# Transposed maxima inside step 5 of an attention unit, a third score bank closed for four scores, and a reordered tail

## What was changed

It lets the plan of the score banks close `ps_m` for four scores around each of its other uses, and waits in `transpose_o` and `transpose_max` for the last exponential that read it. The transposed maxima move into the middle of step 5, and VectorE takes both of its copies of them ahead of the two maxima of that step. Lone steps take the heads in the order 2, 0, 3, 1. The last projection uses `ps_m` and `ps_o` in place of `ps_b`, and the transpose, copies and products behind attention change their order. The last block's second product, residual and store go in halves, and VectorE takes half of the first block's first normalization.

```diff
 ORDER = (2, 3, 0, 1)
+LONE_ORDER = (2, 0, 3, 1)
 PROJ_STEPS = (1, 2, 4, 5, 6, 8, 9)
...
+def step_order(u, s):
+    return LONE_ORDER if u == LAST or u == LAST - 1 and s >= STEPS - LEAD else ORDER
 def third_blocked(u, s, k):
+    i = GH * s + k
     if u == LAST and s >= XT_STEP - 1:
         return True
-    return s in (O_STEP, M_STEP) or (s in (O_STEP + 1, M_STEP + 1) and k < 2)
+    return (u > 0 and GH * O_STEP + 2 <= i < GH * O_STEP + 6) or (u < LAST and GH * M_STEP - 1 <= i < GH * M_STEP + 3)
...
-    plan, used = {}, [0, 0, 0]
+    plan, free, used, opened = {}, {}, [0, 0, 0], None
     for u in range(2 * GROUPS):
...
             for k in range(GH):
+                i = GH * s + k
+                if u > 0 and i == GH * O_STEP + 4:
+                    free["outputs", u], opened = used[2], "outputs"
+                if u < LAST and i == GH * M_STEP + 2:
+                    free["maxima", u], opened = used[2], "maxima"
                 banks = [0, 1] if third_blocked(u, s, k) else [0, 1, 2]
-                bank = min(banks, key=lambda i: used[i])
-                plan[u, s, k] = bank, used[bank]
-                used[bank] = GH * (STEPS * u + s) + k + 1
-    return plan
+                bank = min(banks, key=lambda b: used[b])
+                plan[u, s, k] = bank, used[bank], opened if bank == 2 else None
+                if bank == 2:
+                    opened = None
+                used[bank] = GH * STEPS * u + i + 1
+    return plan, free
...
         def attT_bank(n):
-            return ps_a[1][:, n % 2, :] if n < NBLK - 1 else ps_b[0][:, :]
+            return ps_a[1][:, n % 2, :] if n < NBLK - 1 else ps_m[:, :]
         def proj_bank(n):
-            return ps_a[0][:, n % 2, :] if n < NBLK - 1 else ps_b[1][:, :]
+            return ps_a[0][:, n % 2, :] if n < NBLK - 1 else ps_o[:, :]
...
         ln2_ready = sem("ln2_ready")
+        other_half_ready = sem("other_half_ready")
         xn_ready = sem("xn_ready")
...
-        scores = plan_scores()
+        scores, third_free = plan_scores()
...
-            for n in range(NBLK):
-                sp.wait_ge(res_done, NBLK + n + 1)
-                sp.dma_start(out_t[:, BT * n:BT * (n + 1), :],
-                             x[:, BT * n:BT * (n + 1), :]).then_inc(out_stored, 16)
-            sp.wait_ge(out_stored, 16 * NBLK)
+            spans = [(BT * n, BT * (n + 1)) for n in range(NBLK - 1)]
+            spans += [(TILES - BT, TILES - BT // 2), (TILES - BT // 2, TILES)]
+            for i, (lo, hi) in enumerate(spans):
+                sp.wait_ge(res_done, NBLK + i + 1)
+                sp.dma_start(out_t[:, lo:hi, :], x[:, lo:hi, :]).then_inc(out_stored, 16)
+            sp.wait_ge(out_stored, 16 * len(spans))
...
-            def norm_block(n, dst, ready):
-                for j in range(BT):
+            def norm_block(n, dst, ready, tiles=BT):
+                for j in range(tiles):
                     t = BT * n + j
...
                     pool.wait_ge(xT_done, T_INDEX[1, n - 2] + 1)
-                norm_block(n, xn, ln1_ready)
+                norm_block(n, xn, ln1_ready, BT if n > 0 else BT // 2)
...
                         copy_xT(3, 0)
-                    for k, h in enumerate(ORDER):
+                    for k, h in enumerate(step_order(u, s)):
                         act.wait_ge(s_ready, GH * g + k + 1)
...
                 unit(u, u % 2)
+            copy_xT(3, 1)
             copy_o(2 * GROUPS - 1)
...
                 act.wait_ge(proj_done, NBLK - 2)
-                act.activation(attT[:, 1, :], ps_b[0][:, :], ACT.Identity, bias=b_v[:, 0:1]).then_inc(attT_copied, 1)
-                copy_xT(3, 1)
+                act.activation(attT[:, 1, :], ps_m[:, :], ACT.Identity, bias=b_v[:, 0:1]).then_inc(attT_copied, 1)
                 silu_chunk(NBLK, 2, gate_bank[2])
...
                               ALU.mult).then_inc(weights_ready, 1)
+            dve.wait_ge(rstd_ready, 1)
+            for j in range(BT // 2, BT):
+                ins = dve.tensor_scalar(xn[:, 0, j, :], x[:, j, :], mean[:, j:j + 1], rstd[:, j:j + 1], ALU.add, ALU.mult)
+            ins.then_inc(other_half_ready, 1)
             dve.wait_ge(x_loaded[1], 16)
...
                         v, v_half = (u + 1, 1 - half) if s + LEAD < STEPS else (u + 2, half)
+                        if s == M_STEP and not (last and half == 1):
+                            upper_max(u + 1, g + half, 1 - half)
+                            lower_max(u + 1, 1 - half)
                         if ahead:
                             maxima(v, v_half, (s + LEAD) % STEPS, 0)
-                        if s == M_STEP and not (last and half == 1):
-                            upper_max(u + 1, g + half, 1 - half)
-                        if ahead:
                             maxima(v, v_half, (s + LEAD) % STEPS, 1)
-                        if s == M_STEP and not (last and half == 1):
-                            lower_max(u + 1, 1 - half)
                         if s == O_STEP and not (isinstance(g, int) and u == 0):
...
                 gated(NBLK, 0, 1, up_bank[1])
+                gated(NBLK, 0, 2, up_bank[2])
                 add_projected(NBLK - 1)
                 row_stats(NBLK - 1)
-                gated(NBLK, 0, 2, up_bank[2])
                 dve.wait_ge(stats_done, NBLK)
...
                     norm(n + 2, 2 * NBLK + n + 2, n % 2)
-            residual(2 * NBLK - 1, NBLK - 1)
+            for half, bank in enumerate((ps_o, ps_m)):
+                t = slice(TILES - BT + BT // 2 * half, TILES - BT + BT // 2 * (half + 1))
+                cols = slice(half * BLK // 2, (half + 1) * BLK // 2)
+                rows = x[:, t, :].rearrange("p t d -> p (t d)")
+                dve.wait_ge(down_done, 2 * NBLK + half)
+                dve.scalar_tensor_tensor(rows, bank[:, cols], 0.5, rows, ALU.mult, ALU.add).then_inc(res_done, 1)
...
                 pe.wait_ge((ln1_ready, ln2_ready, xn_ready)[stage - 1], n + 1)
+                if i == 0:
+                    pe.wait_ge(other_half_ready, 1)
                 if i > 0:
...
                 mm.then_inc(down_done, 1)
+            def down_last():
+                pe.wait_ge(hid_done, 2 * CH * NBLK)
+                pe.wait_ge(res_done, 2 * NBLK - 1)
+                for half, bank in enumerate((ps_o, ps_m)):
+                    for j in range(BT // 2 * half, BT // 2 * (half + 1)):
+                        for c in range(CH):
+                            mm = pe.matmul(bank[:, j * P:(j + 1) * P], hid[:, (NBLK - 1) % 2, c, j * P:(j + 1) * P],
+                                           w_down[:, c, :], start=(c == 0), stop=(c == CH - 1))
+                    mm.then_inc(down_done, 1)
...
             def scores_b(u, c, half, s, k):
-                bank, free = scores[u, s, k]
+                bank, free, behind = scores[u, s, k]
                 if free > 0:
                     pe.wait_ge(exp_done, free)
-                if bank == 2 and s in (O_STEP + 1, O_STEP + 2) and u > 0:
+                if behind == "outputs":
                     pe.wait_ge(rows_written, u)
-                if bank == 2 and s in (M_STEP + 1, M_STEP + 2) and u != LAST:
+                if behind == "maxima":
                     pe.wait_ge(m_rows_ready, u + 2)
-                j, a = ORDER[k] // 2, ORDER[k] % 2
+                j, a = step_order(u, s)[k] // 2, step_order(u, s)[k] % 2
                 if s == 0 and a == 0:
...
                     pv(u, g, c, s - 1, part)
-                elif u > 0:
+                elif u == 0:
+                    fill(BLK // 2)
+                else:
                     pv(u - 1, (u - 1) // 2, c, STEPS - 1, part)
-                else:
-                    fill(BLK // 2)
...
                 pe.wait_ge(o_copied, w + 1)
-                if not (isinstance(w, int) and w == 2 * GROUPS - 1):
-                    pe.wait_ge(exp_done, GH * (STEPS * (w + 1) + O_STEP))
-                if isinstance(w, int) and w == 2 * GROUPS - 1:
+                if w == LAST:
                     pe.wait_ge(rows_written, w)
+                    pe.wait_ge(xT_copied, T_INDEX[3, 1] + 1)
                 else:
+                    pe.wait_ge(exp_done, third_free["outputs", w + 1])
                     pe.wait_ge(m_rows_ready, w + 2)
...
                 else:
-                    pe.wait_ge(exp_done, GH * (STEPS * (v - 1) + M_STEP))
+                    pe.wait_ge(exp_done, third_free["maxima", v - 1])
                 if past(v - 1):
...
                             if k == 1:
+                                if s == M_STEP and u != LAST:
+                                    transpose_max(u + 1, 1 - half)
                                 pv_behind(u, g, c, s, 0)
-                        if s == M_STEP and u != LAST:
-                            transpose_max(u + 1, 1 - half)
                         if z in PROJ_STEPS:
...
                             project(PROJ_STEPS.index(z - 1))
-                        if u == LAST and s == XT_STEP:
```

(11 more changed lines are left out.)

## What the kernel has to compute

```python
x = x + 0.5 * ffn(layernorm(x))
x = x + attention(layernorm(x))       # scores / sqrt(8), softmax over 1024 keys, 16 heads, output projection
x = x + 0.5 * ffn(layernorm(x))
# ffn(h) = (silu(h @ wg.T) * (h @ wu.T)) @ wd.T, int weights / 127
```

## The kernel as it stood

| | before |
|---|---|
| median of 3 runs | 886.95 us (886.72 to 886.95) |
| the profiled execution, its time and its span | 886.94 us, 885.3 us |
| TensorE busy (matmul) | 867.0 us, 98% |
| VectorE busy | 749.0 us, 85% |
| ScalarE busy | 632.4 us, 71% |
| GpSimd busy | 67.7 us, 8% |
| granted TensorE clock, mean | 1.00 of full speed |
| share of TensorE in the chain that ended last | 89% |
| residual `x<-ps_o,x` 128x512 (L584), mean of one | 692 ns |

### Its profile

The page is one execution under the profiler, slowest core; times in us unless marked ns, Lnnn a source line. Parts: engine busy times, 40 slices in busy tenths (PEclk is TensorE's granted clock), DMA queues, the critical chain, the costliest instruction groups (busy, mean ns, idle before and its releaser), DMA issues.

```text
span 885.3 us, 17937 instructions
## 1 busy us (share of the span) xinstructions
PE 867.0 (98%) x7230; PEld 384.2 (43%) x7230; DVE 749.0 (85%) x974; ACT 632.4 (71%) x1157; POOL 67.7 (8%) x118
## 2 busy tenths in 40 slices
PE   8999999999999999999999999999999999999997
PEld 6665643333333333333333333333333333355665
DVE  3677799999999999999999999999999999845443
ACT  2343358888888888888888888888888888855231
POOL 5665300000000000000000000000000000001100
PEclk9999999999999999999999999999999999999999
DMA  5145232020202020202011110202020200000011
GB/s 146 65 103 184 107 120 49 3 50 1 50 1 50 3 49 2 50 5 47 15 37 27 25 37 14 50 1 50 3 49 3 49 2 2 2 2 1 24 37 36
DMA packets 17373, 34.34 MB, mean 39 GB/s; under 512 B 3196, under 2 KB 10364, under 8 KB 15244
## 3 DMA queue, kind: packets, MB, share of 16 engines
q1 hardware_dynamic: 17292, 33.21, 14.0%
HBM read 19.79 MB, written 12.58 MB: 37 GB/s over the span
## 4 chain that ended last, share of the span: by engine, by line
PE 89%; ACT 4%; issue 2%; SPq 2%; DVE 1%; DMA 1%; POOL 1%; POOLq 0%; DVEq 0%
PE ps_a L879 34%; PE ps_o L910 30%; PE ps_o L794 4%; PE ps_b L897 4%; PE ps_a L781 3%; PE ps_a L785 3%; ACT probs L508 2%; PE ps_m L935 2%; ACT o_sb L495 2%; PE ps_b L800 1%; PE ps_b L781 1%; PE ps_b L785 1%; DMA q_stack<-xn 1%; PE ps_m L777 1%; PE ps_a L1004 1%
## 5 line engine op out<-in xcount | busy, mean ns | idle before, releaser
L603 DVE TENSOR_REDUCE nmax<-ps_a 128x1 f32<-128x1024 f32 x512 | 613.7, 1218 | 23.9 <-PE ps_a L879 19.6
L508 ACT ACTIVATE probs<-ps_b 128x512 f32<-128x512 f32 x803 | 448.2, 597 | 96.9 <-PE ps_b L897 69.0
L879 PE MATMUL ps_a<-k_stack,q_stack 33*128 33x512 f32 x1024 | 371.8, 444 | 0.1
L910 PE MATMUL ps_o<-probs,v_all 128*9 128x256 f32 x4096 | 316.9, 381 | 9.0 <-ACT o_sb L495 9.0
L897 PE MATMUL ps_b<-q_stack,k_stack 35*128 35x512 f32 x803 | 324.7, 451 | 0.0
L879 PEld LDWEIGHTS ps_a<-k_stack,q_stack 33*128 33x128 f32 x1024 | 150.3, 184 | 213.2 <-DVE nmax L603 116.2
L508 ACT ACTIVATE probs<-ps_m 128x512 f32<-128x512 f32 x221 | 131.5, 595 | 23.4 <-PE ps_m L897 15.5
L897 PEld LDWEIGHTS ps_b<-q_stack,k_stack 35*128 35x128 f32 x803 | 137.9, 184 | 18.8 <-ACT probs L508 17.8
L910 PEld LDWEIGHTS ps_o<-probs,v_all 128*9 128x9 f32 x4096 | 61.7, 88 | 172.4 <-issue 113.5
L897 PE MATMUL ps_m<-q_stack,k_stack 35*128 35x512 f32 x221 | 98.8, 447 | 0.0
L396 POOL TENSOR_SCALAR ln_b<-ln_a 128x4 f32<-128x4 f32 (+1 forms) x18 | 4.2, 234 | 752.7 <-DVE ln_a L554 752.6
(11 more groups left out here) (67 smaller groups left out, 414.0 us busy)
## 6 DMA issues: line engine op xcount, KB each, us to landing
q_stack<-q_halves_scratch SPq DMA_DIRECT2D x64, 128.0 KB
k_stack<-k_halves_scratch SPq DMA_DIRECT2D x64, 128.0 KB
k_halves_scratch<-parts SPq DMA_DIRECT2D x9, 512.0 KB, 3.9
q_halves_scratch<-parts SPq DMA_DIRECT2D x14, 256.0 KB, 2.5
q_stack<-m_rows SPq DMA_DIRECT2D x128, 4.0 KB
out<-x SPq DMA_DIRECT2D x8, 256.0 KB, 2.3
k_halves_scratch<-parts SPq DMA_DIRECT2D x3, 256.0 KB, 3.1
k_halves_scratch<-parts SPq DMA_DIRECT2D x3, 192.0 KB, 5.0
```

Source lines behind the costliest of these rows:

```text
L508: act.activation(probs[:, s % 2, h, :], score_banks[scores[u, s, k][0]][:, :], ACT.Exp, scale=SCALE_QK).then_inc(exp_done, 1)
L603: dve.tensor_reduce(nmax[:, half, j, a, t:t + 1], (bank or ps_a[j])[:, :, :], AX.XY, ALU.max, negate=True).then_inc(max_done, 1)
L879: mm = pe.matmul((bank or ps_a[j])[:, kh, :], q_stack[rows, c, half, a, q0:q0 + P], k_stack[rows, c, a, kh * 512:(kh + 1) * 512], start=Tr ...
L910: mm = pe.matmul(ps_o[VW * h:VW * h + DH + 1, cols], v_all[:, g // BG * KT + s, g % BG * GH + h, :], probs[:, s % 2, h, cols], start=(s == ...
```

## On the chip

The kernel now needs 1.2% less time.

| | before | changed |
|---|---|---|
| median | 886.95 us | 876.69 us (876.53 to 877.00, 4 runs) |
| ratio to before | 1 | 0.9882, 95% interval 0.9869 to 0.9895 |
| span of the profiled execution | 885.3 us | 874.8 us |
| TensorE busy | 867.0 us, 98% | 856.4 us, 98% |
| VectorE busy | 749.0 us, 85% | 750.5 us, 86% |

A forecast was written before the change was run, and what follows sets the result against it. The prediction took TensorE, busy 98% of the span, as the bound, with VectorE close behind. It summed 6 + 3.5 + 1.1 + 0.5 + 0.4 = 11.5 us, from 886.95 to 875.5 us, range 868.5 to 882 us.

The forecast's parts named there:

- TensorE sets the end, VectorE is close behind: Whole kernel: TensorE busy 98% of the span, units repeating every 21.1 us; VectorE needs about 20 us of a unit.
- Step 2 gives 0.2 us a unit, 6 us in all: Attention, step 2: a score's wait for an exponential goes with four scores closed instead of six; 0.2 us over thirty-one units.
- Step 5 gives nothing: Attention, step 5: little expected, as the freed bank wait pays for the earlier transpose of the maxima and both copies.
- The lone steps give 3.5 us: Eleven lone steps: pairing scores saves at most 0.66 us each, 7 us in all; half counted because of ScalarE's exponentials.
- The last projection without its waits gives 1.1 us: Behind attention: the wait for the last projection and its addition is filled with other products, 1.1 us.
- The last store in halves gives 0.5 us: Kernel's end: half the last residual and a smaller last store give 0.5 us.
- The shared first normalization gives 0.4 us: First block: sharing its first normalization gives 0.4 us.
- The forecast way to the other side: Step 5: TensorE waits for two maxima, 0.5 us more a unit, giving 890.5 us; slower was given 0.04.

The follow-up runs named there:

- the maxima's part alone: Kernel before with only four scores closed around the maxima, their transpose in the middle of step 5 and VectorE's copies ahead of that step's two maxima: 888.43 us, 1.0018 of before.

## Review

### Why the prediction was right, and which of its terms were off

The main cause of the gain is one wait of TensorE in step 2 of each attention unit, and it was forecast with its size. A unit has sixteen half-steps of 1.21 us or more, the time from one first load of scores to the next. Before, with the third score bank closed, a score in the first half of step 2 waited for the exponential that read its bank (0.18 us of idle ahead of its load), and the half-step took 1.45 us; it takes 1.22 us now. With the bank's window around the transposed outputs alone changed the kernel took 879.30 us, 7.8 us below the 887.12 us of before beside it, of 10.3 us in all.

- **TensorE sets the end, VectorE is close behind.** Right. TensorE is busy for 98% of the span before and after, and fell by 10.6 us of busy time with a span 10.5 us shorter. VectorE still keeps up at a unit of 20.63 us, in a kernel with the transpose of the maxima back behind step 5 and the outputs' window one score longer.
- **Step 2 gives 0.2 us a unit, 6 us in all.** Right: 20.90 us in place of 21.10 us. The reason given, four closed scores instead of six, was incomplete. With the same four scores closed around the outputs but the rotation of the banks shifted by one score more at the maxima, the wait came back and the kernel took 885.87 us. What counts is which score first takes the bank of its counterpart half a step before, and whether TensorE has a transpose to do just ahead of it; in the changed kernel the 0.59 us of the outputs' transposes stand there.
- **Step 5 gives nothing, since the earlier transpose takes back what the window gives.** Right in its number, by another account. With the window and the transpose of the maxima alone changed the kernel took 888.43 us against 887.12 us, and in the changed kernel the four half-steps of steps 5 and 6 take 5.40 in place of 5.36 us. But the window gave nothing there to be taken back: the bank wait still stands in step 5 with 0.17 us. Nor does the transpose lose time to its last maximum: its load starts 0.42 us after the one ahead of it, as in the kernel before (0.43 us), and as where nothing waits for a maximum (0.42 us in a lone step). What the early place costs is the next half-step, which waits for the delayed maximum and takes 1.34 us; before, the last of the four was long by about half as much (1.28 us).
- **The lone steps give 3.5 us.** Lone steps are the eleven without maxima to make. This term was too large. With the old order of heads alone put back the kernel took 878.63 us, so the order gives 1.9 us. The ceiling of 0.66 us a step was too high: a pair of scores saves 0.22 us, two pairs in eleven steps 4.8 us. And ScalarE holds back more than half of that. In seven steps the first pair gains, but the second score of the second pair loads only when the exponential of the step's first score has ended (777.21 us, load at 777.25 us), so that each gives about 0.26 us, 1.8 us together. In the other four, where two banks are left, nothing is gained: in one of them the paired scores finish 0.22 us sooner and the next pair waits 0.21 us longer. The Trainium skill, in TensorEngine Tiling (Array Packing), Key Properties, says that different tiles can load and multiply in parallel, and under PSUM Bottleneck that tiling speeds up TensorE but not the evacuation; the traces agree with both, by the two loads of a pair in 0.19 us and by the wait of 0.64 us for ScalarE behind them.
- **The last projection without its waits gives 1.1 us.** The stretch from the last transposed outputs to the last second product won 2.09 us, 0.44 us of it a transpose moved ahead into the lone steps; 1.65 us are left. Most of that is what went from the chain: VectorE's addition, 0.70 us, and ScalarE's copy ahead of the projection, 0.70 us too, with 0.07 us around each. No run isolated this term.
- **The last store in halves gives 0.5 us.** The trace has 0.53 us; no run isolated it.
- **The shared first normalization gives 0.4 us.** This term did not come. With GpSimd alone again the kernel took 876.78 us, not told apart from the changed kernel's 876.69 and 876.96 us on two chips, and of the 0.30 us that the trace won up to the first transposed outputs, 0.25 us also came with the outputs' window alone. TensorE's first transpose starts earlier in this pair of traces (8.91 against 9.23 us), but over all traces the starts with and without sharing overlap. What sharing does show is a delay: VectorE takes up the second block's statistics later, GpSimd idles 1.53 us for them in place of 0.36 us and clears the ones of the values behind them, and ScalarE's first silu, which waits for that, starts at 14.27 us in place of 13.74 us.

So the sum, 11.5 us against 10.3 us measured, is near in part because errors cancel. In the trace the lone steps gave 1.7 us less than forecast and the start up to 0.4 us less, while attention gave 0.2 us and the last projection 0.55 us more. The forecast way to the other side, 0.5 us lost a unit in step 5, did not come: 0.04 us were lost.

### What to carry to other kernels

When buffers rotate and one is closed for a while, write out for every user how far back its buffer's last user lies, and look at the first that falls on the group right before it: that one waited here, unless the producing engine had other work just there. The phase in which the rotation meets the window can be worth more than the window's length: with the transpose of the maxima late, closing the bank for one score more around the outputs took the kernel from 875.63 to 868.77 us. And before an engine takes over a share of another's work, follow what both do next: VectorE's half of the first normalization made GpSimd idle 1.53 us in place of 0.36 us for VectorE's next results.

### What the runs showed that was not expected

- A window longer by one score moved the time by 9 us up in one place (876.7 or 877.0 to 885.87 us) and by 6.9 us down in another (875.63 to 868.77 us), with no instruction added or taken away in the units.
- 0.18 us of idle in front of one load costs 0.23 us of a half-step, and no row of a matmul shows idle time for it: the load starts 0.47 us behind its pair's in place of 0.11 us.
- Once one score has waited, the next pairs on the same two banks cost nothing more in the same window: in the kernel before, score 11 starts 0.23 us behind its pair's first, and its half-step without the transposes is 1.21 us.
- The place of the maxima's transpose has a price in a few units only. In the four kernels with it behind step 5 one or two units waited 0.18 to 1.04 us in step 0, where the code waits for the maxima to be loaded; in the six traces with it in the middle of step 5 none did, but with the changed kernel's first normalization on GpSimd alone, and with the maxima's part alone, one unit took 0.25 us longer in step 5.
